# A two-model graph network: the place of the register loads and of the first half of the products in TensorE's step

### What is the reference?

```python
def _sage_conv(x, src, dst, Wl, bl, Wr):
    msg_sum = jax.ops.segment_sum(x[src], dst, num_segments=N_NODES)
    deg = jax.ops.segment_sum(jnp.ones_like(src, dtype=x.dtype), dst, num_segments=N_NODES)
    mean = msg_sum / jnp.maximum(deg, 1.0)[:, None]
    return mean @ Wl.T + bl + x @ Wr.T
...
x = _layernorm(x + _L0_gnn_ref(x, edge_index, ...), axis=-1)   # two convolutions
x = _layernorm(x + _L1_gnn_ref(x, edge_index, ...), axis=-1)   # three convolutions
```

### What was edited?

In both kinds of pass TensorE's step now runs node transposes, projection and edge transposes first, and then `places` and both halves of the products. Before, `places` came first, and the first half of the products stood between the node transposes and the projection.

```diff
@@ narrow_pass, TensorE @@
             def step(g, p):
                 if g is None and p.off == LEAD - 1 and flat is None:
                     turn_nodes(At(0))
-                if g is not None:
-                    at = places(g)
-                    if not is_last(g) and flat is None:
-                        turn_nodes(g.plus(1))
-                    multiply(g, at, 0)
+                if g is not None and not is_last(g) and flat is None:
+                    turn_nodes(g.plus(1))
                 q = turned_before(g, p)
                 if q is not None:
                     project(q)
                 if p is not None and not is_last(p):
                     turn_edges(p.plus(1))
                 if g is not None:
+                    at = places(g)
+                    multiply(g, at, 0)
                     multiply(g, at, 1)
@@ wide_pass, TensorE: the same, without "flat" @@
```

More of the change, by code:

```diff
@@ L1281, in step @@
                     turn_nodes(At(0))
[L1282 to L1286, removed]
+                if g is not None and not is_last(g):
+                    turn_nodes(g.plus(1))
                 q = turned_before(g, p)
```

### What does the profiler show before the change?

One profiled execution on the slowest core, in us unless ns is written; L12 is line 12 of the kernel. 1 busy time (PEld: TensorE's weight loads), 2 busy tenths in 40 slices (PEclk: granted clock), 3 DMA queues, 4 the chain that ended last, 5 costly groups with the idle time before them and its releaser, 6 DMA issues. The chain is left out here.

```text
span 5258.1 us, 154819 instructions
## 1 busy us (share of the span) xinstructions
PE 4834.2 (92%) x40438; PEld 4702.9 (89%) x40439; DVE 3546.9 (67%) x10023; ACT 2572.5 (49%) x7254; POOL 2608.4 (50%) x3137
## 2 busy tenths in 40 slices
PE   1687878899999799999989999999999899999999
PEld 0577777799999799999979999999999799999999
DVE  4466666577777698999956666666666455555556
ACT  0344334688888343343323333333333367767766
POOL 1666665666665444444332233322332366666664
PEclk9999999899999899999989999999999899999999
DMA  0466666677877566666655555555555577777776
GB/s 28 123 172 168 168 165 177 180 228 237 236 231 233 150 205 202 202 204 203 201 158 178 179 176 176 178 179 176 178 176 173 166 235 237 237 235 236 237 236 203
DMA packets 1247004, 1007.21 MB, mean 192 GB/s; under 512 B 69844, under 2 KB 1177713, under 8 KB 1246902
## 3 DMA queue, kind: packets, MB, share of 16 engines
q1 hardware_dynamic: 1171190, 825.23, 50.9%
q0 software_dynamic: 75712, 180.66, 11.6%
HBM read 645.48 MB, written 360.13 MB: 191 GB/s over the span
## 5 line engine op out<-in xcount | busy, mean ns | idle before, releaser
L1320 ACT ACTIVATE f_ring_b<-f_e_product_b,t_rec_all 128x256 f32 (+1 forms) x784 | 328.8, 471 | 899.0 <-PE f_e_product_b L1275 803.0
L1247 PE MATMUL f_product_b<-b_r_all,f_t_hi_b 128*128 128x256 f32 x2352 | 725.7, 309 | 5.2 <-DVE f_onehot_b L1363 4.9
L1178 POOL TENSOR_TENSOR f_held_b<-ones_all 1x1 f32<-1x1 f32 x382 | 74.9, 196 | 1194.8 <-ACT f_e_idx_b L1300 1086.0
L1251 PE MATMUL f_product_b<-b_r_all,f_t_lo_b 128*128 128x256 f32 x2352 | 664.0, 282 | 0.0
L1249 PE MATMUL f_product_b<-b_r_all,f_t_hi_b 128*128 128x256 f32 x2352 | 662.2, 282 | 0.0
L938 DVE TENSOR_TENSOR m_onehot_a<-iota_all,t_win_all 128x512 fp32r<-128x512 f32 (+3 forms) x784 | 485.9, 620 | 254.0 <-PE m_product_a L814 168.8
L1315 ACT ACTIVATE f_t_hi_b<-f_turned_b 128x512 fp32r<-128x512 f32 x588 | 330.5, 597 | 605.0 <-PE f_turned_b L1219 319.1
L1254 PE MATMUL f_product_b<-f_ring_b,f_onehot_b 128*128 x3136 | 625.8, 280 | 0.0
L1355 DVE SCALAR_TENSOR_TENSOR f_t_lo_b<-f_turned_b,f_t_hi_b 128x512 fp32r<-128x512 f32 x588 | 387.8, 687 | 350.8 <-ACT f_t_hi_b L1315 346.4
L806 PE MATMUL m_product_a<-a_r_all,m_t_full_a 128*128 128x128 f32 x3136 | 591.5, 276 | 0.0
L938 DVE TENSOR_TENSOR m_onehot_b<-iota_all,t_win_all 128x512 f32<-128x512 f32 (+1 forms) x392 | 251.1, 641 | 497.7 <-PE m_product_b L814 497.6
(11 more groups left out here) (218 smaller groups left out, 13606.4 us busy)
## 6 DMA issues: line engine op xcount, KB each, us to landing
g<-f_rows_out_b SPq DMA_DIRECT2D x392, 512.0 KB
f_rows_in_b<-g SPq DMA_DIRECT2D x196, 512.0 KB
m_rows_in_b<-g SPq DMA_DIRECT2D x196, 512.0 KB
m_t_full_a<-in_x_flat_dram SPq DMA_DIRECT2D x196, 256.0 KB
h<-m_rows_out_a SPq DMA_DIRECT2D x196, 256.0 KB
m_rows_in_a<-h SPq DMA_DIRECT2D x196, 256.0 KB
m_res_in_a<-in_x_dram SPq DMA_DIRECT2D x196, 256.0 KB
x<-m_rows_out_a SPq DMA_DIRECT2D x196, 256.0 KB
```

The lines of the kernel that those rows point to most:

```text
L1247: pe.matmul(to, t_hi[:, s, k, cols], cv["r2"][:, k, 0, :], start=(t % per == 0 and k == 0), stop=False, skip_group_check=True)
L1251: pe.matmul(to, t_lo[:, s, k, cols], cv["r2"][:, k, 0, :], start=False, stop=False, skip_group_check=True)
```

### How long did it take before?

| what | value |
|---|---|
| profiled execution | 5260.05 us |
| its span | 5258.1 us |
| granted TensorE clock, mean | 0.983 |
| TensorE busy | 4834.2 us, 92% |
| VectorE busy | 3546.9 us, 67% |
| ScalarE busy | 2572.5 us, 49% |
| GpSimd busy | 2608.4 us, 50% |
| TensorE busy from 200 to 700 us (in a1) | 400.20 of 500 us |
| TensorE busy from 950 to 1600 us (in a2) | 631.49 of 650 us |
| TensorE busy from 2700 to 3700 us (in b2) | 999.70 of 1000 us |

### Faster or slower?

Slower: a run takes 6.0% more time than it did.

The changed kernel takes 5567.74 us (5549.85 to 5576.68, 8 runs) against 5248.97 us for the kernel before (5239.8 to 5255.54, 8 runs): a ratio of 1.0605, with a 95% interval of 1.0589 to 1.0621. It is 319 us slower. The prediction had the direction and half of the size: 5410 us, with a range up to 5530 us. Of all the executions behind the times in this document one was slow: with the projection behind the first half of the products the kernel took 11406.38 us once, at a granted clock of 0.436, against 6661.7 to 6679.45 us in its other three executions, which alone its ratio counts; its median counts all four.

The account below looks back on a forecast made before the run. It took TensorE's instruction order, with the load exposed behind the edge-bank wait, as the bound: 59 + 78 + 59 = 196 us lost in a1, a2 and b1, less 36 us for the queue, giving 5410 us, range 5270 to 5530 us.

Parts of the forecast that it names:

- The load costs about 1.1 us: Before the product's first matmul: the load of ring places takes about 1.1 us, from last extra product to that matmul.
- The bound of the start: In a1, a2 and b1: products can begin only 2.1 to 2.3 us after the previous ones ended.
- Exposed would be 1.4, 1.1 and 0.8 us a group: In a1, a2 and b1: load time left uncovered per group by the 6, 10 and 12 matmuls before the products.
- 0.3, 0.4 and 0.3 are kept: In a1, a2 and b1: us a group counted as loss, 59 + 78 + 59 = 196 us.
- 36 us for the queue: Taken off the 196 us for what a queue of issued matmuls on TensorE still covers.
- A longer step lets the copies run ahead of the product: In a1, a2 and b1: a reason to count only 0.3, 0.4 and 0.3 us a group.
- In b1 the edge transposes wait for VectorE: In b1: they wait until VectorE has emptied the previous edges' bank, 1.1 us after the group's last product.
- b2 and b3 do not change: Passes four and five: more matmuls stand in front, TensorE is full, no change expected.
- If the copies finish early: Rival: edge copies finish before TensorE asks, project and transposes cover the load; 5175 us; faster by over 0.2% given 0.10.
- the 84 us: In a1 before the change: TensorE's wait before the product's first matmul, in 133 groups, put down to the load.

### Why the direction was right and the size wrong

**The main cause.** The kernel has five passes: a1 and a2 (narrow), b1 and b2 (wide), b3 (narrow). The change made it 319 us slower (5567.74 against 5248.97 us), and by the profiles two passes hold that: a1 grew by 160.5 us and b1 by 150.2 us. The load of ring places, which reads into TensorE's registers where each product finds its edge rows, was put behind a wait of TensorE and ahead of all of a group's products, and the first half of the products, which had covered such waits, was taken away from there at the same time.

In a1 the wait and the load go in series: in one group the edge bank is free 1.4 us after the last product's end (604.30 against 602.88), and the next product starts 1.2 us later (605.54). Each move alone is cheap. In four kernels with the projection ahead of the products, a1 took 750.6 us with the load at the head and the edge transposes behind the first half, 800.2 us with only the edge transposes moved ahead of the products, 738.2 us with only the load moved back, and 939.1 us with both, so that 189 us come from the two together. With a second bank for the edge transposes and nothing else changed, a1 was 172 us shorter than in the changed kernel; with the load put back at the head, 139 us shorter.

In b1 the load's place is the larger part by far: 107 us with the edge transposes early (1067.2 against 960.0) and 86 us with them late (1042.3 against 956.5), while the transposes' place is worth 25 us or less. How the load costs this in b1 is shown in part only. In the changed kernel it stood behind the projection's wait for the ring (64.4 us), and the first product waited 56.7 us. But with the edge transposes behind the first half the ring's wait was only 16.2 us, in 20 groups, and the first product still waited 76.9 us, in 94. The load itself had become longer: 592 ns in the median in the kernel before, 919 ns in the changed one, 1144 ns with the edge transposes behind the first half. Why it takes longer at these places is open.

In a1 the load takes 592 ns (median). In the group just told it took 642 ns; it started at 604.5, after the edge transposes' wait was over (604.35), and in no group of a1 with such a wait over 0.2 us did it start before the wait's end. Where nothing waits it runs ahead: in a group of b1 it started at 2506.2, and the edge transposes ahead of it in the program at 2507.36. So a wait takes away the lead that the load has over the matmuls, and it then shows in full. The Trainium skill, "DMA: Bandwidth & Descriptors", section "Latency and other measured facts", gives a floor of about 600 ns for such a load; the 592 ns of a1 agree, and the 919 ns of b1 lie above it. The Trainium skill, "Advanced Engine Details and Errata", section "Sequencer Loop", has an engine instruction pushed into a queue, where it waits for its semaphore, and says that "Other engine instructions can be read & queued while ucode executes". The rows of b1 agree where nothing waits (2506.2 against 2507.36); across a wait they do not, as in a1 the load was never ahead of the wait's end.

**Point by point.**

- *The load costs about 1.1 us and would be exposed behind the copy of the edges.* Right in a1: 1.19 us from the start of the transposes to the product. The bound of the start, 2.1 us after the previous product, was low: it was 2.66 us (602.88 to 605.54), as ScalarE began on the product 0.55 us after its end and not 0.13 us (503.16 against 503.03 in the kernel before).
- *Exposed would be 1.4, 1.1 and 0.8 us a group in a1, a2 and b1, of which 0.3, 0.4 and 0.3 are kept, less 36 us for the queue.* This is the step that failed. With the 0.4 us that a1 exposed already, the bounds were 1.0, 1.1 and 0.8 us. Measured over 196 groups: 160.5 us or 0.82 in a1, 19 us or 0.10 in a2, 150.2 us or 0.77 in b1. The reduction to about a third had no row under it, and no run shows the 36 us for the queue. In a1 and b1 the bound was nearly met, in a2 it was hardly touched; the three bounds taken whole would have been 568 us, so they had to be told apart by pass and not reduced alike.
- *A longer step lets the copies run ahead of the product.* Right in a2, where the copy ended 0.05 us after the product and not 1.2 us after it. It cannot be so in a1: there ScalarE empties the low half of that very product before it copies the edge bank, so the copy follows the product however long the step is. The order of ScalarE's step, which the source shows, would have told the two passes apart.
- *In b1 the edge transposes wait for VectorE.* The wait was another one. In the changed kernel no wait of theirs for VectorE is in the rows; the projection, moved to the head, waited 64.4 us for the ring in 88 groups. The first product waited all the same (56.7 us), behind another wait and with a longer load, so that b1's 0.77 us a group are near the bound of 0.8 us in part by luck.
- *b2 and b3 do not change.* Right for b3 (0.7 us). b2 became 30 us shorter. The experiments give this to the load as well: b2 took 1441.2, 1446.3 and 1447.0 us with the load behind the projection, and 1477.5 and 1489.5 us with it at the head. The load in b2 took 1011 ns (median) in the kernel before and 591 ns in the changed one.
- *If the copies finish early, most of the 84 us comes back, 5175 us.* a2 is the pass in which they did, and it had no exposed load to give back. In a1, with the bank wait removed by a second bank, the first product still waited 56 us for nothing but its issue.

With only the projection moved ahead of the first half of the products the kernel took 1.0079 times as long as before. b1 took 956.5 us then, against 922.0 us for the kernel before, profiled in other runs; why, is open, as the ring's wait there is only 11 us.

### What carries over to other kernels?

Keep a load of registers away from the place behind a wait: with the load ahead of a wait that it can fill, or with the wait gone, it costs little, and the two in series cost both. Read the load's own duration at each place too, as it is not a constant. When instructions are moved to the head of a step, ask of each wait in them what the other engine does before it releases it; a copy that stands behind the emptying of the previous product cannot be early. If such a bound says a microsecond a group, do not discount it without a row that shows the cover, and look for that row pass by pass.

### What did the runs show of the hardware?

- The load's price depends on what ran before it: 0.14 us from the start of the transposes to the product in a stretch of b1 without a wait, 1.19 us after a wait in a1 and 1.04 us after one in b1. Behind a wait it starts only when the wait is over.
- The load from the same table is not equally long everywhere. Its median was 591 ns in a1 in the kernel before and 592 ns in the changed one; in b1 592 ns at the head of the step, 919 ns behind projection and edge transposes and 1144 ns behind the projection alone; in b2 1011 to 1116 ns at the head and 591 ns behind. In b1 and b2 the pass is longer where the load is: even in b2, where all of TensorE's waits together are 24 us in the changed kernel and 26 us with the load back at the head, the load at the head cost 31 to 48 us (1477.5 to 1489.5 against 1441.2 to 1446.3 us). In b3 it is not so: 1127.5 us with a median of 905 ns (the load behind the projection, ahead of the edge transposes) and 1125.5 us with 592 ns. What lengthens the load is open.
- Engines that wait for a product do not start at its end in the rows: ScalarE began 0.13 us after it in one group of a1 in the kernel before and 0.55 us after it in one of the changed kernel. The Trainium skill, "Perfetto Trace Analysis", section "Tensor Engine Instruction (MATMUL, LD_WEIGHTS)", says that the end of a matmul is estimated there and that the signal comes after it. The rows agree in both groups, and the gap is not constant.
- With the projection behind the half product the granted clock was 0.78 in a1, a mean over its two levels (1.2 and 2.4 GHz), with TensorE busy 812.89 of 1155.5 us; in the changed kernel it was 0.97 with TensorE busy 638.27 of 946.8 us. The busy share of the pass does not explain it, and the cause is open.
